# When GpSimd places the edges of a second bucket sort: in three portions, or all at once ahead of the first convolution

### Which function is being tuned?

```python
# three times (batch norm and relu after the first two):
weight = jnp.einsum('rb,bio->rio', comp_l, bases_l)
h = jnp.einsum('ni,rio->nro', x, weight)
msg = h[src, etype]
...
agg = jax.ops.segment_sum(msg * norm[:, None], dst, num_segments=N)
return agg + x @ root_l + bias_l
...
# three times, with row = src and col = dst:
msgs = cur[col] * edge_weight[:, None]
cur = jax.ops.segment_sum(msgs, row, num_segments=N)
acc = acc + cur
```

### What was edited?

`CUTS` says how many turns of the placements have been done when each convolution begins. `place("src", 0, CUTS[0])` runs ahead of the first convolution, and `place("src", CUTS[k], CUTS[k + 1])` after the gathers of convolution k, as long as there is such an entry. With one entry, `NSI` = 50, all 50 turns come ahead of the first convolution, and none between.

```diff
 NSI = EC // SU
-CUTS = (38, 44, NSI)
+CUTS = (NSI,)
```

### What did one profiled run look like?

The page is one execution under the profiler, slowest core; times in us unless marked ns, Lnnn a source line. Parts: engine busy times, 40 slices in busy tenths (PEclk is TensorE's granted clock), DMA queues, the critical chain, the costliest instruction groups (busy, mean ns, idle before and its releaser), DMA issues.

```text
span 8601.2 us, 79809 instructions
## 1 busy us (share of the span) xinstructions
PE 6088.5 (71%) x14111; PEld 2066.8 (24%) x14112; DVE 5032.0 (59%) x12874; ACT 793.9 (9%) x2392; POOL 5966.9 (69%) x5856
## 2 busy tenths in 40 slices
PE   7755047777778788777877867777677777677776
PEld 3233012222222222222222221111111111111111
DVE  8977036666646666636666665555555554555556
ACT  5822000000010000020000010000000000000000
POOL 3877776667777667776667647777677777677774
PEclk9955568888888888888888878889889888898998
DMA  5100011111241111241111211111211111211112
GB/s 192 25 4 1 1 26 46 47 46 46 51 130 46 47 46 46 43 141 46 47 46 47 46 32 24 23 23 23 29 23 24 24 23 23 36 23 23 23 24 30
DMA packets 239252, 354.33 MB, mean 41 GB/s; under 512 B 129737, under 2 KB 139802, under 8 KB 238414
## 3 DMA queue, kind: packets, MB, share of 16 engines
q0 software_dynamic: 180352, 239.74, 13.8%
q1 hardware_dynamic: 58396, 109.81, 3.8%
q10 hardware_dynamic: 130, 0.80, 0.0%
HBM read 258.83 MB, written 100.66 MB: 42 GB/s over the span
## 4 chain that ended last, share of the span: by engine, by line
PE 45%; issue 19%; POOL 18%; DVE 8%; another core or an unknown queue 7%; DMA 2%; DVEq 1%; POOLq 0%; ACT 0%; SPq 0%
PE psum L771 43%; POOL placed_src L454 11%; POOL msg L471 7%; DVE sel L1075 2%; DVE agg L1091 2%; DMA msg<-hop_table,stage_idx 2%; PE psum L755 1%; DVEq L1086 1%; DVE bufD L1081 0%; POOL stage_addr L449 0%; DVE bufE L931 0%; DVE node_stats L1152 0%; DVE bufD L1082 0%; DVE cur L1168 0%
## 5 line engine op out<-in xcount | busy, mean ns | idle before, releaser
L771 PE MATMUL psum<-sel,msg 128*128 128x512 f32 (+1 forms) x9672 | 5148.1, 669 | 2117.8 <-issue 1095.7
L1091 DVE TENSOR_TENSOR agg<-agg,psum 128x512 f32 (+1 forms) x2418 | 1642.1, 679 | 3306.5 <-PE psum L771 1607.5
L471 POOL DMA_INDIRECT msg<-hop_table,stage_idx x2418 | 2486.5, 1028 | 1094.6 <-issue 631.5
L471 POOL DMA_INDIRECT msg<-msg_table,stage_idx x2418 | 2414.2, 998 | 1050.3 <-issue 628.1
L771 PEld LDWEIGHTS psum<-sel,msg 128*128 128x128 f32 (+1 forms) x9672 | 1554.0, 177 | 4882.8 <-issue 3752.6
L1075 DVE TENSOR_SCALAR sel<-iota,slots,norm 128x512 f32<-128x512 f32 x2418 | 1304.1, 564 | 12.5 <-ACT agg L576 12.5
L454 POOL DMA_INDIRECT placed_src<-stage_pay,stage_addr x800 | 1022.0, 1278 | 304.9 <-issue 216.2
L1075 DVE TENSOR_SCALAR sel<-iota,slots 128x512 f32<-128x512 f32 x2418 | 1096.5, 492 | 0.1
L505 ACT CAST stage_idx<-slots 128x4 int32<-128x4 f32 x1212 | 232.9, 194 | 6979.9 <-DMA msg<-msg_table,stage_idx 3526.3
L755 PEld LDWEIGHTS psum<-bufD 125*49 125x49 f16 x918 | 95.5, 104 | 842.8 <-issue 683.0
L1122 DVE SCALAR_TENSOR_TENSOR cur<-iota,bufE,psum 128x128 f32<-128x128 f32 x808 | 234.6, 345 | 88.4 <-PE psum L703 56.9
(11 more groups left out here) (176 smaller groups left out, 1613.0 us busy)
## 6 DMA issues: line engine op xcount, KB each, us to landing
msg_table<-sel SPq DMA_DIRECT2D x147, 512.0 KB
msg<-msg_table,stage_idx POOLq DMA_INDIRECT x2418
msg<-hop_table,stage_idx POOLq DMA_INDIRECT x2418
placed_src<-stage_pay,stage_addr POOLq DMA_INDIRECT x800
placed_dst<-edge_rows SPq DMA_DIRECT2D x13, 781.2 KB
hop_table<-sel SPq DMA_DIRECT2D x21, 224.0 KB, 2.8
bufE<-inv_sqrt SPq DMA_DIRECT2D x2, 1568.0 KB, 10.1
out<-cur SPq DMA_DIRECT2D x12, 256.0 KB
```

Of the source, the lines that this page charges most:

```text
L471: g.indirect_dma_start(out=msg[:, b, 0:width], out_offset=None, in_=table, in_offset=bass.IndirectOffsetOnAxis(ap=stage_idx[:, b:b + 1], a ...
L771: t.matmul(psum[0:width, b // 2 % PB, :], msg[:, b, 0:width], sel[:, b % SB, :], start=b % 2 == 0, stop=b % 2 == 1).then_inc(summed, 1)
L1091: v.tensor_tensor(at, at, psum[0:width, q % PB, :], ALU.add).then_inc(added, 1)
```

### How long did it take before?

| | us |
|---|---|
| median of 3 runs (8615.66 to 8631.71) | 8620.33 |
| the profiled execution's own time | 8602.98 |
| span of its profile | 8601.2 |
| GpSimd busy in the span | 5966.9 |
| TensorE busy in matmuls | 6088.5 |
| placements (L454), 800 indirect DMAs, busy | 1022.0 |
| gathers of the three convolutions (L471), 2418 indirect DMAs, busy | 2414.2 |

### What was predicted before the run?

GpSimd's placements ahead of the first convolution were taken to bound the kernel: 309 us added there less 63 us regained at the later two gives 246 us on 8620, 8866 us. The text gives no bounds for the range, only what it allows for.

### What happened to the run time?

Change in run time: +2.9%.

The changed kernel took 8872.4 us (median; 8866.87 to 8879.76) beside 8626.02 us for the kernel before, a ratio of 1.0287 with a 95% interval of 1.0269 to 1.0305: slower by 246 us (the interval is 232 to 263 us). The forecast was 8866 us, from 246 us on 8620.

A forecast was written before the change was run, and what follows sets the result against it.

The forecast's parts named there:

- That nothing hides the added turns: Ahead of the first convolution: each added turn delays the first gather whole; hiding them (8557 us) was given hardly any chance.
- The size of the cost, 12 x 25.76 = 309 us: On GpSimd ahead of the first gather: 12 added turns of 16 placements, 25.76 us each, add 309 us.
- the forecast 1481 us: On GpSimd: when the first gather should come, against 1171.57 us before, after 309 us of added turns.
- The gain, 63 us: Ahead of the second and third convolutions: removing six turns each gives back about 33.7 and 29.2 us.
- That the turns between are hidden up to the table's end: Between convolutions: GpSimd places while other engines build the next table; only what outlasts it costs, 63 us in all.
- That TensorE's longer idle time costs nothing more: Behind the first gather: everything moves as a whole, with a few us of clock allowed only at two later restarts.

### Why was the prediction right?

The main cause: all placements and all gathers are issued by GpSimd in one order, and ahead of the first convolution GpSimd is the last engine to be ready. Twelve turns more of placements there delay the first gather by twelve whole turns. Between the convolutions only the end of the same turns had been in the way. With those twelve turns left out altogether the kernel took 0.9926 of the time before, and with them ahead of the first convolution 1.0287; the difference, 311 us, is 25.9 us a turn.

- **That nothing hides the added turns.** The forecast let every turn that is put ahead of the first gather delay it whole. TensorE had finished its preparation at 861 us and stood idle for 313 us until the first gathered rows; after the change it stood idle for 653 us. There was no other work that the added turns could run beside. This held.
- **The size of the cost, 12 x 25.76 = 309 us.** By the ratios of the changed kernel and of the kernel without the later turns it is 311 us, give or take 24. In the one profile of the changed kernel the first gather came 332 us later, at 1503 us and not at the forecast 1481 us: 23 us more. From the thirteenth turn to the first gather took 681.5 us before and 990.6 us after, 309.1 us more for twelve turns, so the size of a turn was right. The other 22 us lie in the first twelve turns, which both programs have alike: 396 us there and 374 us before. In three other kernels with the same first 38 turns they took 368, 376 and 377 us, so this part differs from profile to profile without a change to it; the forecast took it as fixed.
- **The gain, 63 us.** The forecast took what the turns between two convolutions outlast the table by: the time from ScalarE's first index instruction to the gather, less 0.2 us for that instruction, 33.7 and 29.2 us. With the later turns left out the kernel gained 64 us (45 to 82). In the traces of before and after, the two stretches became shorter by 29.7 and 25.9 us, 56 us in all, a little under the forecast. Part of it is that the 0.2 us were too few: the gather followed the index instruction's beginning by 1.04 us both times. The rest is that the indices themselves came 3.2 and 2.5 us later after the preceding first gather than before.
- **That the turns between are hidden up to the table's end.** With four turns before each of the two later convolutions and 42 ahead of the first, GpSimd still waited 21.57 and 26.02 us for the indices, and the kernel lost 47 us (33 to 62), near 4 x 25.8 - 63 = 40 us. Had each of the twelve turns between the convolutions cost a twelfth of the 63 us, it would have lost 82 us.
- **That TensorE's longer idle time costs nothing more.** The forecast moved everything behind the first gather as a whole. The first convolution's gathers took 1155.4 us before and 1155.0 us after, at a mean granted clock of 0.86 in both. With the twelve turns all placed before the second convolution the kernel lost 132 us (117 to 146), near 6 x 25.8 - 29 = 126 us, that is six more turns exposed whole, less the 29 us by which the third convolution starts earlier: an exposed turn costs the same at either place.

That the medians differ by the forecast 246 us to the microsecond is luck: their interval is 232 to 263 us, and the two profiles differ by 266 us, 332 less 56 at the places of the change, 3 more up to the propagation steps and 12.5 less in them.

### What carries over to other kernels?

Work that one engine issues in order has a price only where that engine comes last, so ask of each place what the others are doing then: here some 125 us between two convolutions were free (GpSimd's waits of 126.17 and 125.31 us with no turns there) and the stretch ahead of the first convolution was not. Count in whole turns what outlasts the slot: four turns of 25.8 us fit, six did not. To move all of it to one side gave back 64 us at the slots and cost 311 us at the place without one.

### What did the runs show of the hardware?

In the preparation, from about 160 to 410 us, many of the placements' instructions on GpSimd last 2.12 us and not the 1.19 us of later. In the first twelve turns 52 of 192 lasted over 2 us in the kernel before and 83 in the changed one; from 450 us to the first gather none did in either. Two excerpts of the timeline of the kernel before, GpSimd and then VectorE:

```profile
215.82 2.12 POOL L454 DMA_INDIRECT placed_src<-stage_pay,stage_addr  x1 [0.31 <-issue]
218.24 2.12 POOL L454 DMA_INDIRECT placed_src<-stage_pay,stage_addr  x1 [0.30 <-issue]
220.66 2.12 POOL L454 DMA_INDIRECT placed_src<-stage_pay,stage_addr  x1 [0.30 <-issue]
```

```profile
216.08 1.47 DVE L1001 TENSOR_SCALAR bufE<-iota,bufD 125x392 f16<-125x392 f16 x6
217.47 0.46 DVE L1003 TENSOR_SCALAR bufE<-iota,bufD 125x128 f16<-125x128 f16 x1
...
218.50 1.47 DVE L1001 TENSOR_SCALAR bufE<-iota,bufD 125x392 f16<-125x392 f16 x6
219.89 0.46 DVE L1003 TENSOR_SCALAR bufE<-iota,bufD 125x128 f16<-125x128 f16 x1
```

VectorE is at work without a pause there (50.00 us busy in the 50 us from 200 us), on 16-bit operands, and in these rows both engines run at one period, 2.42 us (218.24 - 215.82 and 218.50 - 216.08). The Trainium skill, page "SBUF — State Buffer", section "SBUF: two separate sides", says that while VectorE runs an operation in a performance mode that uses two ports, GpSimd is locked out of the port pair that they share and can't write the descriptors of its DMAs. The trace agrees in so far as the instruction is longer by 0.93 us and in step with VectorE. It fits less well that from 280 to 300 us VectorE was as busy (20.00 us) with the same operations while the placements begun there took 1.18 to 1.27 us. No run here took VectorE's operations away, or shows which mode they ran in, so the cause is argued and not shown. How many of the early placements are long differs between the five profiles, whose kernels are alike there: with 49, 52, 56, 56 and 83 of them over 2 us the first twelve turns took 368, 374, 376, 377 and 396 us. Why it differs stays open.
